# Early tiles of an attention kernel regrouped: 64-row products set beside the scores

## The diff under test

Six of the eight v tiles and the second pair's two q tiles become row pairs of two tiles, in the second half of duos 0 to 3: turn 0 of both tiles (24 matmuls of 64 rows), the first half of the second unit's scores, turn 1, the second half of the scores. Turn 1 waits for a semaphore that turn 0 raises. Both tiles of a pair are ready only after turn 1. Tiles V7 and K(1, 0) are placed behind the second unit's scores of duos 2 and 1; duo 0 holds three tiles and duo 3 two, where they held two and three. VectorE evacuates a pair of v tiles between the two maxima of the odd unit; ScalarE takes a pair of q tiles between the two halves of exponentials.

```diff
--- before.py
+++ after.py
@@ -50,17 +50,14 @@
 
 
 QK_ORDER = [("K", 0, 0), ("Q", 0, 0), ("Q", 0, 1), ("K", 0, 1)]
-QK_ORDER += [(kind, pair, half) for pair in range(1, PAIRS) for kind in ("Q", "K") for half in range(2)]
+QK_ORDER += [("K", 1, 0), ("Q", 1, 0), ("Q", 1, 1), ("K", 1, 1)]
+QK_ORDER += [(kind, pair, half) for pair in range(2, PAIRS) for kind in ("Q", "K") for half in range(2)]
 
 FIRST, SECOND, WHOLE = (0, 1), (2, 3), (0, 1, 2, 3)
 DUOS = UNITS // 2
 PROLOGUE = QK_ORDER[:4]
-FILL = {
-    0: ([("V", 0)], [("V", 1)]),
-    1: ([("V", 2), ("Q", 1, 0)], [("V", 3)]),
-    2: ([("V", 4), ("Q", 1, 1)], [("V", 5)]),
-    3: ([("V", 6), ("K", 1, 0)], [("V", 7)]),
-}
+BLOCKS = {0: (("V", 1), ("V", 2)), 1: (("V", 3), ("V", 4)), 2: (("V", 5), ("V", 6)), 3: (("Q", 1, 0), ("Q", 1, 1))}
+FILL = {0: ([("V", 0)], []), 1: ([], [("K", 1, 0)]), 2: ([], [("V", 7)]), 3: ([], [])}
 for _n, _tile in enumerate(QK_ORDER[7:]):
     FILL[4 + _n] = ([_tile], [])
 ROW_PAIRS = {5: (("Q", 2, 0), ("Q", 2, 1)), 9: (("Q", 3, 0), ("Q", 3, 1))}
@@ -84,7 +81,10 @@
             _free = pv_banks(1 - _pair % 2)
             if _k > 0 and _k % SC == SC - 1:
                 _turn = 1
-            for _tile in _first + _second:
+            for _tile in _first + list(BLOCKS.get(_duo, ())) + _second:
+                if _tile == ("V", 0):
+                    BANK_USERS.append((_tile, 0))
+                    continue
                 BANK_USERS.append((_tile, _free[_turn]))
                 _turn = 1 - _turn
         if _k >= 0 and _k % SC == 0:
@@ -113,8 +113,13 @@
     if kind == "QK" and duo in ROW_PAIRS:
         return []
     if kind == "QK" and duo - 1 in ROW_PAIRS:
-        return list(ROW_PAIRS[duo - 1])
+        return list(ROW_PAIRS[duo - 1]) if place == 0 else []
     return [t for t in FILL.get(duo, ([], []))[place] if (t[0] == "V") == (kind == "V") and t[0] != "W"]
+
+
+def block_tiles(kind, duo):
+
+    return [t for t in BLOCKS.get(duo, ()) if (t[0] == "V") == (kind == "V")]
 
 
 NF4_LINES = ((6, "A"), (8, "B"), (4, "A"), (10, "B"), (2, "A"), (12, "B"), (0, "A"), (14, "B"))
@@ -318,7 +323,7 @@
             "wqk_hi", "wqk_split", "wv_hi", "wv_split", "wp_hi", "wp_split"))
         ready = {k: sem(f"{k}_tile_ready") for k in ("QK", "V", "W")}
         evacuated = {k: sem(f"{k}_tile_evacuated") for k in ("QK", "V", "W")}
-        qk_tile_hi = sem("qk_tile_hi")
+        qk_tile_hi, first_turn = sem("qk_tile_hi"), sem("first_turn")
         scores_ready, max_ready, exp_done = ([sem(f"{n}{h}") for h in range(2)] for n in (
             "scores_ready", "max_ready", "exp_done"))
         max_joined, shift_ready, weight_ready, sums_weighed, sum_ready, factor_ready = (sem(n) for n in (
@@ -470,29 +475,40 @@
                 if CH - 1 in chunks and 2 in passes:
                     mm.then_inc(ready[tile_count(t)[0]], 1)
 
-            def row_pair(tiles, turn):
-
-                pair = tiles[0][1]
+            def row_pair(tiles, turn, block=None):
+
+                if turn == 1 and block is not None:
+
+                    pe.wait_ge(first_turn, block + 1)
                 if turn == 0:
                     for t in tiles:
                         pe.wait_ge(*left_bank(bank_user_before(t)))
-                    pe.wait_ge(qk_split, 2 * pair + 1)
+                    if tiles[0][0] == "V":
+                        pe.wait_ge(wv_split, CH)
+                    else:
+                        pe.wait_ge(qk_split, 2 * tiles[0][1] + 1)
                 steps = [(c, a, m) for c in range(CH) for a, m in SPLITS]
                 for at, (c, a, m) in enumerate(steps):
                     for h in range(2):
                         t = tiles[h ^ turn]
                         rows = slice(HD * h, HD * (h + 1))
-                        mm = pe.matmul(tile_ps[BANK[t]], wqk[pair][rows, a, c, 0:P], xn[rows, m, c, cols(t[2])],
+                        if t[0] == "V":
+                            stationary, moving = xn[rows, a, c, t[1] * P:(t[1] + 1) * P], wv[rows, m, c, :]
+                        else:
+                            stationary, moving = wqk[t[1]][rows, a, c, 0:P], xn[rows, m, c, cols(t[2])]
+                        mm = pe.matmul(tile_ps[BANK[t]], stationary, moving,
                                        start=(turn == 0 and at == 0), stop=(turn == 1 and at == len(steps) - 1))
                 if turn == 1:
-                    mm.then_inc(ready["QK"], 2)
-
-            def scores(k):
+                    mm.then_inc(ready[tiles[0][0] if tiles[0][0] == "V" else "QK"], 2)
+                elif block is not None:
+                    mm.then_inc(first_turn, 1)
+
+            def scores(k, halves=(0, 1)):
                 pair, s = k // SC, k % SC
                 if s % 4 == 0 and k > 0:
 
                     pe.wait_ge(evacuated["QK"], max(tile_count(("Q", pair, 1))[1], tile_count(("K", pair, s // 4))[1]))
-                for half in range(2):
+                for half in halves:
                     if k == 0:
 
                         pe.wait_ge(evacuated["QK"], tile_count(("Q", 0, half))[1])
@@ -620,7 +636,14 @@
                         fill_tile(t, WHOLE)
                 for j, chunks in EARLY_H.get(duo, ()):
                     projection(j, chunks)
-                scores(2 * duo + 1)
+                if duo in BLOCKS:
+
+                    row_pair(BLOCKS[duo], 0, duo)
+                    scores(2 * duo + 1, (0,))
+                    row_pair(BLOCKS[duo], 1, duo)
+                    scores(2 * duo + 1, (1,))
+                else:
+                    scores(2 * duo + 1)
                 for t in second:
                     fill_tile(t, WHOLE)
                 if duo > 0:
@@ -922,12 +945,14 @@
             for k in range(UNITS):
                 exponentials(k, 0, 0)
                 exponentials(k, 0, 1)
+                if k % 2 == 1:
+                    for t in block_tiles("QK", k // 2):
+                        qk_tile(t)
                 exponentials(k, 1, 0)
                 exponentials(k, 1, 1)
                 half_weights(k)
-                if k % 2 == 0:
-                    for t in tiles_of("QK", k // 2, 0):
-                        qk_tile(t)
+                for t in tiles_of("QK", k // 2, k % 2):
+                    qk_tile(t)
                 if k % SC == 1 and k > SC:
                     attention_hi(k // SC - 1)
                 if k % SC == 2 and k > SC:
@@ -1207,15 +1232,18 @@
                 maximum(k, 0)
                 if place == 1:
                     reciprocal_sum(k - 1)
+                    evacuate(block_tiles("V", duo))
                 maximum(k, 1)
                 joint_maximum(k)
                 if place == 0 and k > 0:
                     reciprocal_sum(k - 1)
                 if place == 1:
-                    evacuate(tiles_of("QK", duo, 0))
+                    evacuate(tiles_of("QK", duo, 0) + block_tiles("QK", duo))
                 evacuate(tiles_of("V", duo, place))
                 for step in nf4_folds(k):
                     nf4_fold(step)
+                if place == 1:
+                    evacuate(tiles_of("QK", duo, 1))
                 for half, c in W_CENTRE.get(k, ()):
                     w_centre(half, c)
                 if k in (0, 2, 4):
```

## The computation

```python
xn = group_norm(x)                      # 32 groups
qkv = einsum('oc,bcl->bol', w_qkv, xn) + b_qkv
q, k, v = split(qkv)                    # 8 heads of 64 channels
weight = softmax(einsum('bct,bcs->bts', q * scale, k * scale), axis=1)   # over t
a = einsum('bts,bcs->bct', weight, v)
x = x + w_proj @ a + b_proj
```

## Baseline

| what | value |
|---|---|
| time, median of 3 | 356.02 us (355.56 to 356.29) |
| profiled execution, slowest core | 354.5 us span |
| PE busy | 339.8 us, 96% |
| DVE busy | 264.2 us, 75% |
| ACT busy | 176.2 us, 50% |
| POOL busy | 171.2 us, 48% |
| granted TensorE clock | full in all 40 slices |
| maximum over one half, DVE L1077 | 1216 ns each |
| one exponential, ACT L914 | 686 ns, and 202 ns for its sum |

### Its profile

One profiled execution on the slowest core, in us unless ns is written; L12 is line 12 of the kernel. 1 busy time (PEld: TensorE's weight loads), 2 busy tenths in 40 slices (PEclk: granted clock), 3 DMA queues, 4 the chain that ended last, 5 costly groups with the idle time before them and its releaser, 6 DMA issues.

```text
span 354.5 us, 5340 instructions; the slowest of 8 cores (352.8 to 354.5 us)
## 1 busy us (share of the span) xinstructions
PE 339.8 (96%) x1820; PEld 231.9 (65%) x1820; DVE 264.2 (75%) x417; ACT 176.2 (50%) x422; POOL 171.2 (48%) x297
## 2 busy tenths in 40 slices
PE   1998999999999999999999999999999999999996
PEld 1875666575465555655344467788888778878775
DVE  3677756767888778678887499869994375489886
ACT  1667556543877668766666935603181332224300
POOL 0224244676677667686444414968750500048450
PEclk9999999999999999999999999999999999999999
DMA  7967000000006000000620023000002000000033
GB/s 191 255 207 240 0 3 0 1 2 0 0 2 238 2 0 3 1 2 0 237 61 1 2 92 147 0 0 2 0 11 109 3 2 0 0 0 2 0 118 120
DMA packets 5786, 18.19 MB, mean 51 GB/s; under 512 B 1024, under 2 KB 1536, under 8 KB 4864
## 3 DMA queue, kind: packets, MB, share of 16 engines
q1 hardware_dynamic: 5760, 17.86, 15.4%
HBM read 15.76 MB, written 2.10 MB: 50 GB/s over the span
## 4 chain that ended last, share of the span: by engine, by line
PE 73%; DVE 8%; POOL 6%; issue 6%; ACT 4%; DMA 2%; SPq 0%; POOLq 0%; DVEq 0%; ACTq 0%
PE fill L431 16%; PE scores L505 12%; PE scores L431 11%; PE pv_ps L431 11%; PE fill L518 8%; PE pv_ps L518 6%; POOL total L1638 5%; DVE neg_max L1077 2%; ACT probs L914 2%; DMA x_in<-in_x 2%; PE fill L485 2%; PE pv_ps L552 2%; PE pv_ps L485 2%; DVE centred_t L1259 1%; PE pv_ps L687 1%
## 5 line engine op out<-in xcount | busy, mean ns | idle before, releaser
L914 ACT ACTIVATE probs<-scores,neg_max 128x512 f32<-128x512 f32 x128 | 86.2, 686 | 52.4 <-DVE neg_max L1077 46.5
L1077 DVE TENSOR_REDUCE neg_max<-scores 128x2 f32<-128x1024 f32 x56 | 67.0, 1216 | 22.1 <-PE scores L505 22.0
L505 PE MATMUL scores<-qq,kk 64*128 64x512 f32 x384 | 53.7, 408 | 2.1 <-ACT probs L914 1.6
L505 PEld LDWEIGHTS scores<-qq,kk 64*128 64x128 f32 x384 | 33.8, 184 | 26.7 <-issue 13.4
L518 PE MATMUL pv_ps<-probs,vs 128*64 128x512 f32 x128 | 30.1, 601 | 0.2
L518 PE MATMUL fill<-probs,vs 128*64 128x512 f32 x128 | 29.8, 600 | 0.1
L1543 POOL TENSOR_TENSOR max_shift<-joint_max,neg_max 128x4 f32<-128x4 f32 x32 | 11.6, 362 | 37.9 <-DVE joint_max L1084 37.7
L1638 POOL TENSOR_TENSOR total<-tok 128x512 f32<-128x512 f32 x4 | 6.9, 1714 | 40.9 <-DVE tok L1435 28.2
L431 PE MATMUL pv_ps<-xn,wqk 128*128 128x512 f32 x96 | 26.5, 403 | 0.0
L914 ACT ACTIVATION_READ_ACCUMULATOR probs<-scores,neg_max 128x1 f32 x128 | 25.9, 202 | 0.0
L1569 POOL TENSOR_TENSOR vs<-v_sb,factor 128x128 f32<-128x128 f32 x64 | 24.2, 400 | 2.5
(11 more groups left out here) (200 smaller groups left out, 673.8 us busy)
## 6 DMA issues: line engine op xcount, KB each, us to landing
x_in<-in_x SPq DMA_DIRECT2D x4, 512.0 KB, 7.2
raw_qk<-in_w_qk SPq DMA_DIRECT2D x8, 256.0 KB, 13.9
wkv_raw<-in_w_kv SPq DMA_DIRECT2D x1, 2048.0 KB, 9.1
x_res<-in_x SPq DMA_DIRECT2D x4, 512.0 KB, 7.0
out<-tok SPq DMA_DIRECT2D x7, 256.0 KB, 2.4
raw_v<-in_w_v SPq DMA_DIRECT2D x1, 1024.0 KB, 12.2
raw_p<-in_w_proj SPq DMA_DIRECT2D x1, 1024.0 KB, 8.2
nf_q<-in_qidx SPq DMA_DIRECT2D x1, 1024.0 KB, 10.1
```

The source lines that it names most:

```text
L505: mm = pe.matmul(s_ps[half][:, cols(h)], kk[rows, pair % 2, a, s * P:(s + 1) * P], qq[rows, pair % 2, m, cols(half)], start=(n == 0), stop ...
L914: nc.scalar.activation(probs[at][:, h, cols(half)], s_ps[half][:, cols(h)], ACT.Exp, bias=neg_max[:, at, half, h:h + 1], accum_out=row_sum ...
L1077: nc.vector.tensor_reduce(neg_max[:, k % DEEP, half, :], s_ps[half][:, :].rearrange("p (h n) -> p h n", h=2), AX_X, ALU.max, negate=True). ...
```

## A guess before measuring

TensorE was taken to set the pace in duos 0 to 3, other engines having slack. Gains 1.44 + 0.9 less waits 1.0 and 0.3 gave 1.0 us, so 355.0 us, between 353.9 and 356.2, chance of faster 0.58.

## Timing with the edit

The kernel now needs 0.71% more time.

The changed kernel takes 358.77 us (358.3 to 359.08) against 356.24 us for the kernel before: 2.5 us slower, ratio 1.0071 with a 95% interval of 1.0061 to 1.0082. Faster by 1 us had been forecast. Five of the 89 executions behind this document, four of the kernel before and one of the last experiment's, ran with a lower clock on a whole die and are left out of every figure.

What follows compares the result with a forecast made beforehand.

Steps and rivals of the forecast that it cites:

- reuse a bank that is just being emptied: Tiles behind the scores in duos 1 and 2: a wait of about 0.1 to 0.2 us each, 0.3 in the sum.
- its way to a slower time: VectorE, held by turn 1's wait, delays scores about 0.6 us in duos 1 to 3 and at second pair; slower: 0.11.
- A separate excursion to 64-row work: TensorE, duos 0 to 3: each separate switch from 128-row to 64-row work costs 0.48 us.
- Three excursions fewer: Duos 0 to 3: eight excursions to 64 rows before, five afterwards, 3 x 0.48 = 1.44 us gained.
- The stall of the first duo: Second unit's scores in duo 0 take 2.24 us instead of about 1.6 and start late; about 0.9 us gained.
- The wait in unit 2's scores: Before their second half, TensorE waits about 0.9 to 1.2 us for V1 and V2's evacuations, a maximum and exponentials.

Runs made afterwards that it cites:

- the last experiment: Changed kernel with GpSimd's four subtractions in units 5 and 7, plus V1 and V2 evacuated behind unit 1's second maximum: 356.21 us.
- the v tiles first in three units: Changed kernel with VectorE evacuating the pair of v tiles ahead of the reciprocal in units 1, 3 and 5: 357.74 us.

## Review

### Why the prediction was wrong

The forecast was 355.0 us, 1 us faster; the change made the kernel 2.5 us slower.

**The main cause.** TensorE waits 2.07 us ahead of tile V7 for a bank, and on some cores its clock falls behind that wait. V7 reuses the bank of V5. V5's evacuation was put behind a reciprocal in VectorE's order; that reciprocal waits for a sum from GpSimd, which first has two NF4 lines (2.13 us) and a weight subtraction (1.27 us) to do. With the evacuation moved ahead of the reciprocal in that one unit and nothing else changed, the kernel took 356.46 us instead of 358.77, 2.3 of the 2.5 us. With TensorE's and VectorE's order left as it is and only GpSimd's subtractions moved out of the way, it took 356.02 us. Both runs cut the wait, to 0.74 and 0.84 us.

**The step that failed: the tiles behind the scores "reuse a bank that is just being emptied: about 0.1 to 0.2 us each".** For K(1, 0) that was right (0.2 us late). For V7 it was 2.1 us. The estimate took the end of turn 1 as the moment from which VectorE evacuates. It left out what stands ahead in VectorE's order: a pair of weight subtractions, a maximum that starts only after them, and the reciprocal with its wait for another engine. In the kernel before, the same reciprocal found its sum ready, and TensorE had no wait ahead of the tile behind those scores.

**Not in the sum: the clock.** After the 2.07 us of idle the granted clock fell from 2.4 GHz towards 1.2 on some cores: V7 took 4.37 us instead of 3.02 on one, and the duo 18.6 instead of 17.05. In the five runs of the changed kernel 2 to 4 of the 8 cores had a mean clock of 0.995, not always the same ones. With waits of 1.63 us or less in this stage, no core of any other kernel measured here had a mean under 0.998. The metric is the slowest core, so it pays nearly every time. The kernel with the v tiles first in three units has the same path on an undisturbed core as the changed kernel (70.48 and 70.26 us) and takes 1.0 us less; that puts the clock's share at about 1 us of the 2.5.

**Not in the sum: the next duo.** The duo after the changed ones grew from 10.36 to 11.81 us. VectorE reaches unit 8's first maximum 2.5 us after those scores start, where it was 1.0 us before. The forecast had this as its way to a slower time, near 357.0, with VectorE held by the wait for turn 1. It gave that a chance of 0.11. The place was right, the mechanism only in part: 0.6 us of the 1.45 went when GpSimd's subtractions were moved. The other 0.85 us fits the short duo 3, which lost 3.4 us and has no tile behind its last scores any more. VectorE's work from unit 7's second maximum to unit 8's first takes 5.3 us, and TensorE is at unit 8 only 4.4 us after unit 7's last scores start. Unit 8's first maximum is 1.86 us behind the start of its scores with the subtractions moved, and just as late with them left in place and a duo 3 that is 0.88 us longer; duo 4 takes 11.2 us in both. No run that gives duo 3 its old length has shown it outright.

**What was right.** A separate excursion to 64-row work was priced at 0.48 us: with the blocks made as 128-row tiles at the same places, duo 3, which is free of waits, took 12.86 instead of 11.98 us, 0.44 us for each of two more excursions. The Trainium skill has the mechanism in TensorEngine Tiling (Array Packing), Key Properties: changing the tiling mode, and not merely the tile, drains the engine; the trace agrees that the switch costs time. Three excursions fewer were forecast, one each in duos 1, 2 and 3. Duo 3 holds one tile fewer and is 3.41 us shorter, and a tile takes about 2.9 us, so its excursion gave 0.5; duos 1 and 2 are about 0.45 us shorter each once their waits are taken off. The stall of the first duo, put at 0.9 us, went too: that duo holds one tile more and is only 1.48 us longer, so about 1.4 us went there. The wait in unit 2's scores was put at 0.9 to 1.2 us and came out at about 0.8.

**Where the gain is.** On an undisturbed core switches and stall gave about 2.8 us, where 2.3 had been forecast. The waits in duos 1 and 2 took 3.2 us, of which V7's is 2.1, where 1.3 had been forecast, and the next duo took 1.45. So the stage ended 1.8 us later; the clock adds the rest on the slowest core. With the subtractions moved, gain and waits cancel (68.48 us in both kernels, and a time of 356.02 against 356.2). No variant here was faster than the kernel before beyond its interval, so a net gain stays unproven.

### What to carry to other kernels

An evacuation that frees a bank TensorE soon wants must not stand behind an instruction that waits for a third engine: follow the queue of the engine that empties the bank, item by item, back to what each one waits for. Swapping the order wholesale isn't the cure, as it helped in one unit (2.3 us) and cost 1.7 us in another, where the value product needed the delayed reciprocal. Denser TensorE work spends the slack that hid late side engines, so price the next stage as well, and count a long idle stretch of TensorE as a risk to the clock beside its own length: here 2.07 us of idle cost about 1 us more that way.

### What the hardware showed beside that

The fall of the clock is not certain on a core: with the same idle of 2.05 to 2.07 us ahead of V7, cores 0, 1, 6 and 7 fell (V7 in 4.37 to 4.62 us) and cores 2 to 5 did not (3.01 to 3.06 us) in one execution. The Trainium skill (TensorE: Matmul & The Clock Gate, What's actually happening) has the clock depend on how busy the array has recently been; the trace agrees, as the clock of the four cores was full in every stretch before the idle one and full again from 74 us on. The means of 0.998 and 0.999 in the other kernels don't come from this stage: on core 0 of the kernel before the clock was full to 352 us and 0.73 behind that, with TensorE's work done.

VectorE and GpSimd slowed each other. Two weight subtractions of VectorE took 1.30 us where GpSimd had no large instruction under way and 1.71 us beside its NF4 lines (one of the two took 1.10 us, the other 0.69), and two of those lines took 2.13 us instead of 1.31. The Trainium skill (SBUF — State Buffer, SBUF: two separate sides) describes one pair of SBUF ports that these two share as an exclusive lock, taken by VectorE when it reads two SBUF inputs while GpSimd's instruction reads SBUF too, as these subtractions and lines do. The durations agree with that. In the kernel before, the subtractions of the same unit ran beside nothing of that size and took 1.29 us, so the tighter overlap after the change made the late engines later still.
